# Slot numbers carried in the rows sent to the experts, in place of a list scattered beside them

**Profiler page.** How to read it: one execution, slowest core, us unless ns; L and a number is a source line. 1 busy time by engine, 2 the same in 40 slices (tenths; PEclk the granted TensorE clock), 3 DMA queues, 4 the chain that set the end, 5 groups by cost and what they waited for, 6 DMA issues and landing times. The chain is left out here.

```text
span 4272.7 us, 35926 instructions
## 1 busy us (share of the span) xinstructions
PE 3415.9 (80%) x10447; PEld 1701.0 (40%) x10448; DVE 2428.8 (57%) x3026; ACT 1474.4 (35%) x2744; POOL 758.7 (18%) x646
## 2 busy tenths in 40 slices
PE   4788878787879785699699797979797979786991
PEld 1333323333333332366344343434343434344771
DVE  4699999999999999222133433333333333342335
ACT  1544535353535342133132323232323232322440
POOL 0000303030302113222100202020202020205551
PEclk9899989899989897799899898989898989897996
DMA  2122322232323242522200000000000010124447
GB/s 79 56 65 82 71 78 75 75 82 70 84 74 77 78 80 78 162 64 64 98 18 23 25 23 25 23 25 21 26 14 34 7 40 5 43 118 133 150 148 264
DMA packets 167475, 294.53 MB, mean 69 GB/s; under 512 B 33847, under 2 KB 90951, under 8 KB 166115
## 3 DMA queue, kind: packets, MB, share of 16 engines
q1 hardware_dynamic: 137202, 234.59, 19.2%
q0 software_dynamic: 26592, 55.83, 3.8%
q10 hardware_dynamic: 3600, 3.15, 0.2%
HBM read 200.58 MB, written 92.89 MB: 69 GB/s over the span
## 5 line engine op out<-in xcount | busy, mean ns | idle before, releaser
L399 POOL DMA_INDIRECT sorted<-rows,new_pl x192 | 256.9, 1338 | 2944.6 <-DVE new_pl L507 1482.4
L1123 PE MATMUL ps<-hs,ident 128*128 128x512 f32 x1024 | 556.8, 695 | 232.6 <-DVE hs L1231 232.6
L1225 DVE TENSOR_TENSOR_SCAN hs<-dA,hs 128x2048 f32<-128x2048 f32 x128 | 565.4, 4418 | 7.4 <-DVE hs L1217 0.9
L1820 PE MATMUL ps<-pT,V 128*128 128x512 f32 x1024 | 449.3, 593 | 7.0 <-DVE pT L1928 7.0
L1181 ACT ACTIVATE dA<-dl,w_An 128x511 f32<-128x511 f32 x512 | 326.1, 709 | 339.8 <-DVE hs L1225 338.1
L1123 PEld LDWEIGHTS ps<-hs,ident 128*128 128x128 f32 x1024 | 221.6, 223 | 555.1 <-DVE hs L1231 278.1
L1911 DVE TENSOR_REDUCE mx<-ps 128x4 f32<-128x2048 f32 x64 | 146.6, 2291 | 343.0 <-remote 183.6
L1217 DVE TENSOR_TENSOR hs<-u,bb 128x2048 f32<-128x2048 f32 x128 | 292.5, 2285 | 14.0 <-PE ps L1123 13.3
L1231 DVE TENSOR_TENSOR hs<-hs,cb 128x2048 f32<-128x2048 f32 x128 | 290.0, 2266 | 0.0
L405 POOL DMA_INDIRECT list<-new_slot,new_pl x192 | 271.9, 1416 | 88.9 <-issue 58.0
L1352 POOL DMA_INDIRECT slots<-og,idt x232 | 222.6, 959 | 336.2 <-DVE og L1452 207.4
(11 more groups left out here) (290 smaller groups left out, 5092.8 us busy)
## 6 DMA issues: line engine op xcount, KB each, us to landing
bb<-bcd SPq DMA_DIRECT2D x128, 256.0 KB
cb<-bcd SPq DMA_DIRECT2D x128, 256.0 KB
xg<-sorted SPq DMA_DIRECT2D x232, 128.0 KB, 2.0
slots<-zeros SPq DMA_DIRECT2D x136, 128.0 KB, 1.9
mb<-modd SPq DMA_DIRECT2D x64, 256.0 KB, 4.0
qrg<-slots SPq DMA_DIRECT2D x16, 1024.0 KB, 8.3
rg<-slots SPq DMA_DIRECT2D x36, 256.0 KB, 3.2
w_Lr<-in_Lora SPq DMA_DIRECT2D x9, 576.0 KB, 3.7
```

Source lines behind the costliest of these rows:

```text
L399: pool.indirect_dma_start(M.sorted, bass.IndirectOffsetOnAxis(new_pl[:, t, i:i + 1], 0), v.rows[:, t, :], None).then_inc(M.listed, 16)
L1123: ins = pe.matmul(ps[:, j, :], ident[:, :], m.hs[:, N % 3, j, :], start=False, stop=(N % NS == NS - 1))
L1225: dve.tensor_tensor_scan(state, m.dA[:, N % 2].rearrange("p j t -> p (j t)"), state, 0.0, ALU.mult, ALU.add).then_inc(s_h, 1)
L1820: ins = pe.matmul(ps[:, 6 + j, :], V[:, m, h * D + j * P:h * D + (j + 1) * P], pT[:, i % 2, h % 2, m, :], start=(h == 0 and m == 0), stop= ...
```

**Timings so far.**

| what | before |
|---|---|
| median of three runs | 4290.48 us |
| the profiled execution's own time | 4274.46 us |
| its span in the profile | 4272.7 us |
| TensorE matmul busy | 3415.9 us (80%) |
| VectorE busy | 2428.8 us (57%) |
| ScalarE busy | 1474.4 us (35%) |
| GpSimd busy | 758.7 us (18%) |
| mean granted TensorE clock | 0.908 |

**Reference program.**

```python
scores = jax.nn.softmax(xf @ Wg, axis=-1)
weights, indices = jax.lax.top_k(scores, 4)
...
for e in range(E):
    pos = jnp.nonzero(pair_expert == e, size=C, fill_value=P)[0]
    valid = pos < P
    ...
    xg = xf[tok]
    out = swiglu(xg, W1[e], W2[e], W3[e]) * w[:, None]
    y = y.at[tok].add(out)
```

**Change tried.** A row of the sorted memory grows from 256 to 272 numbers, and its last 16 hold the slot number. GpSimd writes it into the rows before each scatter, with a copy of the rows for each choice (in the mixers, where there is room for one copy, each choice waits until the one before has landed). The list, its first filling, its scatters and its reading back are gone; in the expert stage GpSimd takes each tile's slot numbers from the loaded rows, and the load of a later tile waits for that. Unused places scatter to spare slots ahead of the pairs' own.

```diff
+ROW = D + 16
-EARLY_TILE = 7
+AHEAD = 4
...
-            M.sorted = dram("sorted" + n, [M.places, D])
-            M.list = dram("list" + n, [M.places, 1], I32)
+            M.sorted = dram("sorted" + n, [M.places, ROW])
...
-                    for M, t in ((M0, nowhere[0]), (M1, nowhere[1])):
-                        F = M.places // P
-                        pool.iota(t[:, :], pattern=[[1, F]], base=N * M.K, channel_multiplier=F).then_inc(masks, 1)
...
-                    sp.wait_ge(masks, 3)
-                    for M, t in ((M0, nowhere[0]), (M1, nowhere[1])):
-                        sp.dma_start(M.list.rearrange("(p f) o -> p (f o)", p=P), t[:, :]).then_inc(scratch, 16)
+                    sp.wait_ge(masks, 1)
+                    for M in (M0, M1):
                         sp.dma_start(M.sorted[M.spare:M.spare + P, :], zeros[:, :]).then_inc(scratch, 16)
...
+        def send_choice(pool, M, v, i):
+            for t in range(TT):
+                pool.indirect_dma_start(M.sorted, bass.IndirectOffsetOnAxis(new_pl[:, t, i:i + 1], 0),
+                                        v.rows[:, i % v.R, t, :], None).then_inc(M.listed, 16)
+
+        def number_rows(pool, v, i):
+            pool.tensor_copy(v.rows[:, i % v.R, :, D:ROW],
+                             new_slot[:, :, i:i + 1].to_broadcast([P, TT, ROW - D])).then_inc(r_id, 1)
+
+        def send_rows(pool, M, v):
+            pool.wait_ge(r_pl, 2)
+            for i in range(M.K):
+                number_rows(pool, v, i)
+            pool.wait_ge(r_ra, 1)
+            pool.wait_ge(r_rd, 1)
+            for i in range(M.K):
+                if i:
+                    pool.tensor_copy(v.rows[:, i, :, 0:D], v.rows[:, 0, :, 0:D]).then_inc(r_id, 1)
+                pool.wait_ge(r_id, M.K + i)
+                send_choice(pool, M, v, i)
+
+        def send_rows_in_turn(pool, M, v, k):
             pool.wait_ge(r_ra, k + 1)
             pool.wait_ge(r_rd, k + 1)
             pool.wait_ge(r_pl, (2 + M.K) * k + 2)
-            for t in range(TT):
-                for i in range(M.K):
-                    pool.indirect_dma_start(M.sorted, bass.IndirectOffsetOnAxis(new_pl[:, t, i:i + 1], 0),
-                                            v.rows[:, t, :], None).then_inc(M.listed, 16)
-
-        def send_slots(pool, M):
-            for t in range(TT):
-                for i in range(M.K):
-                    pool.indirect_dma_start(M.list, bass.IndirectOffsetOnAxis(new_pl[:, t, i:i + 1], 0),
-                                            new_slot[:, t, i:i + 1], None).then_inc(M.listed, 16)
+            for i in range(M.K):
+                if i:
+                    pool.wait_ge(M.listed, 16 * TT * (M.K * k + i))
+                number_rows(pool, v, i)
+                pool.wait_ge(r_id, M.K * k + i + 1)
+                send_choice(pool, M, v, i)
...
                         def load_rows(t, r, s, row):
                             reuse(sp, e_tx, t - 3)
+                            reuse(sp, e_id, t - 3)
                             sp.dma_start(xg[:, s, :], M.sorted[bass.ds(row, P), :]).then_inc(M.gathered[s], 16)
...
-                        def scatter(t, r, s, _):
+                        def keep_slots(t):
+                            pool.wait_ge(M.gathered[t % 4], 16 * (t // 4 + 1))
+                            pool.tensor_scalar(idt[:, t:t + 1], xg[:, t % 4, D:D + 1], spare[:, t:t + 1], None, ALU.max).then_inc(e_id, 1)
+
+                        def scatter(t):
+                            pool.wait_ge(e_id, t + 1)
                             pool.wait_ge(e_od, t + 1)
                             pool.indirect_dma_start(M.slots, bass.IndirectOffsetOnAxis(idt[:, t:t + 1], 0),
-                                                    og[:, s, :], None).then_inc(M.stored[s], 16)
-
-                        send_slots(pool, M)
-                        pool.wait_ge(M.listed, 32 * TT * M.K * B)
-                        for g in range(G):
-                            pool.indirect_dma_start(li[0:in_group[g], g, :], None,
-                                                    M.list.rearrange("(c q) o -> c (q o)", q=P),
-                                                    bass.IndirectOffsetOnAxis(tile_list[0:in_group[g], g:g + 1], 0)
-                                                    ).then_inc(M.indexed, 16)
-                        pool.wait_ge(M.indexed, 16 * G)
-                        for g in range(G):
-                            n = in_group[g]
-                            pool.tensor_copy(lf[0:n, g, :], li[0:n, g, :]).then_inc(e_lf, 1)
-                        pool.wait_ge(e_id, 1)
+                                                    og[:, t % 4, :], None).then_inc(M.stored[t % 4], 16)
+
+                        pool.iota(spare[:, :], pattern=[[P, NT]], base=0, channel_multiplier=1,
+                                  allow_small_or_imprecise_dtypes=True).then_inc(e_sp, 1)
+                        pool.wait_ge(e_sp, 1)
+                        for t in range(AHEAD):
+                            keep_slots(t)
                         for t in range(NT):
-                            scatter(t, t // 4, t % 4, None)
+                            scatter(t)
+                            if t + AHEAD < NT:
+                                keep_slots(t + AHEAD)
...
-                            if isinstance(t, int) and t == EARLY_TILE:
-                                for g in range(G):
-                                    n = in_group[g]
-                                    pe.wait_ge(e_lf, g + 1)
-                                    pe.transpose(lists[:, P * g:P * g + n], lf[0:n, g, :], ident[0:n, 0:n])
...
-                            if isinstance(t, int) and t == EARLY_TILE:
-                                act.activation(idt[:, :], lists, ACT.Copy).then_inc(e_id, 1)
```

More of the change, by code:

```diff
@@ L58, in __init__ @@
         self.spare = experts * self.region
-        self.none = self.spare + self.tiles * P
+        self.none = self.spare + P
         self.places = self.none + P * TT * K1
@@ L116, in build @@
         epst = sb("epst", [P, 1])
-        zeros = sb("zeros", [P, D])
+        zeros = sb("zeros", [P, ROW])
         off = sb("off", [P, E0 + E1])
@@ L122, in build @@
         slot = sb("slot", [P, TT, K1])
-        new_slot = sb("new_slot", [P, TT, K1], I32)
+        new_slot = sb("new_slot", [P, TT, K1])
         new_pl = sb("new_pl", [P, TT, K1], I32)
@@ L129, in build @@
         tab_e = sb("tab_e", [1, M1.tiles], I32)
-        tile_list = sb("tile_list", [P, -(-M1.tiles // P)], I32)
         tab_z = sb("tab_z", [1, M1.tiles], I32)
@@ L138, in build @@
         for M, n in ((M0, "0"), (M1, "1")):
-            M.sorted = dram("sorted" + n, [M.places, D])
-            M.list = dram("list" + n, [M.places, 1], I32)
-            M.slots = dram("slots" + n, [N * M.K + M.places, D])
+            M.sorted = dram("sorted" + n, [M.places, ROW])
+            M.slots = dram("slots" + n, [P * M.tiles + N * M.K + P * TT * M.K, D])
+            M.pairs = M.slots[P * M.tiles:, :]
             M.weight = dram("weight" + n, [B + 1, P, TT * M.K])
@@ L149, in number_slots @@
         def number_slots(pool, M):
-            return pool.iota(slot[:, :, :], pattern=[[P * M.K, TT], [1, K1]], base=0, channel_multiplier=M.K,
+            return pool.iota(slot[:, :, :], pattern=[[P * M.K, TT], [1, K1]], base=P * M.tiles, channel_multiplier=M.K,
                              allow_small_or_imprecise_dtypes=True)
@@ L155, in build @@
         with ExitStack() as st:
-            nowhere = [sb("nowhere", [P, M.places // P], I32, scope=st) for M in (M0, M1)]
             with nc.Block() as block:
@@ L160, in _ @@
                     pool.memset(zeros[:], 0.0).then_inc(masks, 1)
-                    for M, t in ((M0, nowhere[0]), (M1, nowhere[1])):
-                        F = M.places // P
-                        pool.iota(t[:, :], pattern=[[1, F]], base=N * M.K, channel_multiplier=F).then_inc(masks, 1)
                     for t, v in ((epst, EPS), (ones, 1.0), (mean, 1.0 / D), (ident, 0.0), (tri, 1.0), (carry, 0.0)):
                         pool.memset(t[:], v).then_inc(masks, 1)
-                    pool.wait_ge(masks, 9)
+                    pool.wait_ge(masks, 7)
                     pool.affine_select(out=ident[:, :], in_=ident[:, :], compare_op=ALU.not_equal, fill=1.0,
@@ L182, in _ @@
                 def _(sp):
-                    sp.wait_ge(masks, 3)
-                    for M, t in ((M0, nowhere[0]), (M1, nowhere[1])):
-                        sp.dma_start(M.list.rearrange("(p f) o -> p (f o)", p=P), t[:, :]).then_inc(scratch, 16)
+                    sp.wait_ge(masks, 1)
+                    for M in (M0, M1):
                         sp.dma_start(M.sorted[M.spare:M.spare + P, :], zeros[:, :]).then_inc(scratch, 16)
                     for q in range(TT * K0):
-                        sp.dma_start(M0.slots[N * K0 + P * q:N * K0 + P * (q + 1), :], zeros[:, :]).then_inc(scratch, 16)
```

(69 more changed lines are left out.)

**After the run.** Run time went down by 4.7%.

The kernel with the change takes 4085.32 us (median of four runs, 4083.04 to 4087.93) against 4289.94 us (median of four, too): a ratio of 0.9525, 95% interval 0.9514 to 0.9536, so 204.6 us less. The two profiled executions differ by 187.8 us of span (4272.7 and 4084.9 us), as the one before was itself faster than its median: single executions of the kernel before lie anywhere from 4274.5 to 4302.0 us.

| stretch | before, us | after, us | difference |
|---|---|---|---|
| setup, to GpSimd's first write of the mixers | 34.9 | 32.5 | -2.4 |
| mixers, to the first load of the first expert stage | 1732.2 | 1729.5 | -2.7 |
| first expert stage, to its last output tile | 303.6 | 302.6 | -1.0 |
| attention stages and routing, to the first load of the second expert stage | 1809.7 | 1640.9 | -168.8 |
| that load to the first output tile | 16.7 | 10.7 | -6.0 |

What follows compares the result with a forecast made beforehand. The prediction put the gain on TensorE's waits for GpSimd's lists at the expert stages' heads, plus the start: 6.7 + 1 + 2, near 10 us, perhaps two more, giving 4279 us from 4290.5, between 4263 and 4297.

Steps and rivals of the forecast that it cites:

- the list scatters in the mixers and in attention: Mixers and attention: scatters run while VectorE and TensorE are busy; nothing counted for them or the row copies replacing them.
- The start: Very start: fills of list memory go, 1.10 us of iota and two issues of 0.4 us, together 2 us.
- The head of the second expert stage: TensorE's 6.04 us stall before turning the list goes, turning takes another 0.69 us; a quieter start may add two.
- The first expert stage: TensorE is late by some 1.2 us at a tile at its head; about 1 us expected back.
- The reading of slot numbers: Steady second expert stage: GpSimd's new reading takes 0.2 to 0.4 us a tile, fitting in 0.48 us left.
- the way to the other side: Second expert stage: GpSimd at 1.86 us a tile paces it, 0.12 us more each, about 4300 us; chance of slower 0.15.

**Why the prediction was wrong.**

The prediction was 4279 us, between 4263 and 4297; measured were 4085.3 us. The direction was right, the size and the main cause were not.

- **The step that failed** was that the list scatters in the mixers and in attention "run while VectorE and TensorE are busy", so that nothing was counted for them, nor for the copies of rows that take their place. In attention that is where the gain is. The main cause: in each of seven stages GpSimd made 32 scatters in a row, and VectorE and ScalarE took up TensorE's results late, VectorE after waits of 25.1 to 26.5 us. The change ends that in two ways at once: it halves the scatters and puts a 1.05 us copy between every four. Together they took 23.9 us off a stage's period of 218.4 us. Either way alone gives most of it: in the kernel before, leaving out the attention stages' list scatters took 20.5 us off the period (143 us in seven stages), and keeping all scatters but pausing 1.33 us after every fourth took off 23.8 us (166 us). Conversely, the new kernel with its copies made first, so that its 16 scatters follow one another, took 45 us more. A pause of 0.39 us took only 0.6 us off the period.
- **It could have been seen beforehand.** In the profile before, VectorE's reduction to the maxima has 343.0 us of idle time ahead of it, 183.6 us of which no instruction here ended. That is over 4% of the span on a chain that sets the stage's end. That GpSimd was busy for 18% of the span and that the others had work beside it was taken to mean that its scatters cost nothing; an engine that nobody waits for by name was still holding the others.
- **In the mixers** nothing was counted, and nearly nothing came: 2.7 us. VectorE is busy for 90% or more of nearly every slice of the page there.
- **The start** was priced at 2 us and gave 2.4.
- **The head of the second expert stage**, where TensorE waited for the list, was priced at 6.7 us and perhaps two more. At the tile that waited, tile 7, the stage is 16.9 us earlier after its first load (13.7 us in place of 30.6). The wait for the list was right and was not all: VectorE also stood there 5.96 us in a wait that no recorded instruction ended, beside the last batch's list scatters: the same effect as in attention, and not foreseen here either.
- **The first expert stage** was to give 1 us and gave 1.0 over its whole length. The wait of 1.20 us that it was read from ended with the load of a tile's rows, not with the list; it is gone, and why is not shown.
- **The reading of slot numbers** was estimated at 0.2 to 0.4 us a tile within 0.48 us free. It takes 0.30 us, and GpSimd needs 1.56 us where a tile took 1.74. (The least gap of 0.30 us between two scatters is not in the four rows it was read from, where the least is 0.50; other scatters of the trace have it.) But the steady part isn't free of cost: from tile 7's turning to the last output tile, 153 tiles later, the second expert stage takes 280.34 us in place of 275.76, 4.6 us more, or 0.03 us a tile. Of the way to the other side, 0.12 us a tile, a quarter came; what of the change costs it was not tried.

So all terms outside attention come to 19 us in the traces, where 10 to 12 were foreseen; the term set to zero, in attention, was 169 us. What remains open is the path inside the chip by which the scatters hold the others up. That TensorE's signals are what is late is a reading of the order of the late starts; the trace shows these and idle DMA engines, not the signal itself. The size of the writes is not it (sixteen extra scatters a stage cost 69 us with 64 bytes a token and 78 us with 4), and the same 2048 numbers written by SyncE, if earlier in the stage, cost 2 us. Whether it is the length of a run or the share of time without pauses that counts was not tried apart, nor whether a pause without work in it does as well.

**What to carry to other kernels.**

Read idle time that no instruction ended as a question, and look what ran beside it on the engine that seems to be free: the engine with 18% busy time decided 4% here. When GpSimd sends many scatters in a row beside a stage that goes back and forth between TensorE and the engines behind it, try a microsecond of other work after every few, or fewer scatters; it costs a line and tells at once whether the stage was held up. A change that moves data and happens to put work between scatters should be tested with the two apart, before the gain is put down to the data. And compare the period of the repeated stage in the traces, not the total time alone: executions of the kernel before differed by 28 us, as much as the short pause seemed to gain.

**What was not expected of the hardware.**

- Indirect scatters of GpSimd at one per 1.26 us, 32 in a row, came with waits of up to 26.5 us on TensorE's results, while the DMA engines' share was 0.02; TensorE started 0.05 us after the copy of ScalarE that it waited for at the same time. Up to the ninth scatter of such a row no late start was seen.
- With 1.33 us between scatters after every fourth no such wait is left in the attention stages (period 194.7 us in place of 218.4); with 0.39 us it stays (217.9 us).
- In attention the wait ended 2 to 5 us after the last scatter's end: 4.1 us with 32 in a row (3488.1 to 3492.19), 2.4 us with 16 (3380.67 to 3383.11). At the head of the second expert stage it ended while the scatters still went on (3896.76, the last scatter from 3899.30).
